# A decaying linear attention by halves of 256 tokens in a fused two-layer kernel

**Profiler page.** One profiled execution on the slowest core, in us unless ns is written; L12 is line 12 of the kernel. 1 busy time (PEld: TensorE's weight loads), 2 busy tenths in 40 slices (PEclk: granted clock), 3 DMA queues, 4 the chain that ended last, 5 costly groups with the idle time before them and its releaser, 6 DMA issues.

```text
span 971.8 us, 17598 instructions; the slowest of 8 cores (968.5 to 971.8 us)
## 1 busy us (share of the span) xinstructions
PE 950.8 (98%) x5071; PEld 459.8 (47%) x5071; DVE 640.8 (66%) x1150; ACT 480.1 (49%) x799; POOL 164.8 (17%) x214
## 2 busy tenths in 40 slices
PE   8999999999999999999899999999999999999997
PEld 4566445344454545444445444444444444444443
DVE  3253749383846647484677799978777777866665
ACT  3477644565646555454464555554444443223223
POOL 3113610322202333102002121110111100000000
PEclk9999999999999999999999999999999999999999
DMA  9989973637173443834988779998978785244312
GB/s 180 155 119 202 156 168 78 162 63 176 45 118 107 96 115 98 184 94 104 190 196 159 191 128 205 174 177 177 181 131 132 131 141 126 83 151 152 109 65 88
DMA packets 135772, 133.82 MB, mean 138 GB/s; under 512 B 84224, under 2 KB 113024, under 8 KB 132608
## 3 DMA queue, kind: packets, MB, share of 16 engines
q1 hardware_dynamic: 110816, 81.62, 34.0%
q0 software_dynamic: 24720, 50.88, 33.0%
q10 hardware_dynamic: 144, 0.20, 0.1%
HBM read 126.92 MB, written 31.46 MB: 163 GB/s over the span
## 4 chain that ended last, share of the span: by engine, by line
PE 89%; DVE 4%; DMA 2%; issue 2%; ACT 1%; POOL 0%; SPq 0%; DVEq 0%; ACTq 0%; POOLq 0%
PE pb L853 29%; PE pb L915 12%; PE pb L784 12%; PE pb L791 6%; PE pb L817 5%; PE pb L731 4%; PE pb L625 3%; PE pb L798 3%; PE pb L641 3%; PE pb L774 2%; PE pb L555 2%; DMA arena<-xT 2%; PE pb L726 1%; PE pb L716 1%; PE pb L812 1%
## 5 line engine op out<-in xcount | busy, mean ns | idle before, releaser
L853 PE MATMUL pb<-arena 128*128 128x512 f16 x1344 | 290.4, 379 | 0.0
L853 PEld LDWEIGHTS pb<-arena 128*128 128x128 f16 x1344 | 131.4, 98 | 158.4
L915 PE MATMUL pb<-arena 128*128 128x512 f16 (+2 forms) x696 | 145.7, 372 | 1.2 <-ACT arena L1194 1.1
L784 PE MATMUL pb<-arena 128*128 128x512 bf16 x512 | 122.9, 384 | 4.9 <-DMA arena<-arena 2.6
L1906 POOL TENSOR_TENSOR arena<-arena 128x512 f32<-128x512 f32 (+3 forms) x81 | 89.2, 1101 | 153.0 <-ACT arena L1083 150.1
L1257 DVE BATCH_NORM_STATS2 st<-arena 128x6 f32<-128x512 f32 x160 | 102.9, 685 | 10.1 <-DVE arena L1383 2.9
L915 PEld LDWEIGHTS pb<-arena 128*128 128x128 f16 x696 | 67.1, 98 | 79.9 <-issue 2.1
L1083 ACT ACTIVATE arena<-pb 128x512 bf16<-128x512 f32 (+2 forms) x144 | 78.4, 558 | 31.5 <-PE pb L625 20.7
L784 PEld LDWEIGHTS pb<-arena 128*128 128x128 bf16 x512 | 50.3, 99 | 64.7 <-issue 7.9
L1169 ACT ACTIVATE arena<-arena 128x512 f16<-128x512 f32 x72 | 45.2, 628 | 70.1 <-DVE arena L1498 70.1
L1287 DVE SCALAR_TENSOR_TENSOR arena<-arena,pb 128x512 f32<-128x512 f32 x48 | 32.7, 684 | 65.4 <-PE pb L817 62.2
(11 more groups left out here) (193 smaller groups left out, 1207.2 us busy)
## 6 DMA issues: line engine op xcount, KB each, us to landing
arena<-wgu POOLq DMA_DIRECT2D x24, 1024.0 KB, 11.1
arena<-x SPq DMA_DIRECT2D x7, 2048.0 KB, 9.6
x2d<-arena SPq DMA_DIRECT2D x32, 256.0 KB, 2.6
y<-arena SPq DMA_DIRECT2D x15, 512.0 KB, 2.9
arena<-xT POOLq DMA_DIRECT2D x6, 1024.0 KB, 25.4
hsd<-arena SPq DMA_DIRECT2D x12, 512.0 KB, 8.1
arena<-wdT POOLq DMA_DIRECT2D x12, 512.0 KB, 12.1
arena<-hsd SPq DMA_DIRECT2D x8, 768.0 KB, 8.2
```

What stands on the lines that cost most here:

```text
L784: mm = t.matmul(bank[:], M_s[:, ch, 128 * m:128 * (m + 1)], x2T[n % 2][:, ch, :], start=(ch == 0), stop=(ch == 7))
L853: mm = t.matmul(pb[bank][:], w[:, m, ch, :], x[:, ch, :], start=(first and ch == 0), stop=(ch == 3), skip_group_check=not first)
L915: mm = t.matmul(pb[bank][:, lo:hi], a[:, i // 2, i % 2, :], b[i][:, lo:hi], start=(first and i == 0), stop=(i == 11), skip_group_check=not ...
```

**Starting point.**

| | before |
|---|---|
| median of the timed runs | 972.62 us |
| the profiled execution, time | 973.34 us |
| its span on the slowest core | 971.8 us (the cores: 968.5 to 971.8) |
| TensorE busy | 950.8 us (98%) |
| VectorE busy | 640.8 us (66%) |
| ScalarE busy | 480.1 us (49%) |
| share of the chain of waits on TensorE | 89% |

**Task.**

```python
Q, K, V = X @ W_Q, X @ W_K, X @ W_V          # X: (4, 4096, 1024), f32
A = einsum('btc,bsc->bts', Q, K)
A = A * where(t >= s, 0.99 ** (t - s), 0)
out = swapaxes(A @ V, -2, -1).reshape(B, T, C)
...
x = layernorm(x + first_attention(x));  x = layernorm(x + mixture(x))
x = layernorm(x + out(x));              x = layernorm(x + silu_ffn(x))
```

**Patch.** Chunks 1 to 6 are done in halves of 256 tokens. New groups U (eight per chunk, at places 18 to 23 of the chunk) multiply the first 256 rows of the chunk into the state ahead of the output; VectorE adds them to the scaled `Tst`, ScalarE casts the sum to a second bf16 state `Sp2`, and the queries of the second half use `Sp2`, those of the first `Sp`. The T groups then take only the last 256 rows. Scores and their product with V stay inside each half. Two key tiles share one bank, so there are two A groups in place of four. Chunks 0 and 7 and all places of other work are as before. `Sp2` lies where `xTw[0]` was, and SyncE waits for the last output group of chunk 6 before the stores that follow.

```diff
@@ -54,6 +54,9 @@
 THIRD = (0, 1, 2, 4, 5, 6, 3, 7)
 SUMS_0, SUMS_1 = NP - 10, NP - 5
 TOKS = tuple(NP + i for i in (-4, -3, -2, -1))
+HALVED = (1, 2, 3, 4, 5, 6)
+U_AT = (18, 19, 20, 21, 21, 22, 23, 23)
+SP2_AT = (19, 20, 21, 22, 22, 23, 24, 24)
 WO_0 = (22, 22, 24, 29, 30, 34, 40, 48)
 LN1_0 = (25, 52)
 GATES = (32, 38, 43, 45, 48)
@@ -137,7 +140,7 @@
 
 def wo_at(w, i):
 
-    return base(w) + WO[i] + SH_W[w] if w else WO_0[i]
+    return base(w) + (WO)[i] + SH_W[w] if w else WO_0[i]
 
 
 def ln1_at(w):
@@ -225,11 +228,20 @@
     n, g = divmod(p - R0, NG)
     if not 0 <= n < NW:
         return keys
+    if g >= 16 and n in HALVED:
+        first = [("A", n, 1)] if g == 22 else [("V", n, g - 16)] if g < 20 else [("O", n, g - 24)] if g >= 24 else []
+        return keys + first + [("U", n, m) for m in range(8) if g == U_AT[m]] + (
+            [("A", n, 0)] if g == 20 else [])
     if g >= 16:
         return keys + [("VAO"[(g - 16) // 4], n, g % 4)]
     if g % 2 == 0:
         return keys + [("Q", n, g // 2)]
     return keys + ([("T", n - 1, g // 2)] if n else [])
+
+
+def key_tiles(n, i):
+
+    return [(i, 256), (i + 2, 512)] if n in HALVED else [(i, 512)]
 
 
 def r_order(end=NP):
@@ -334,6 +346,7 @@
         Vp = [at(o_qm + (8 + i) * KB, KB) for i in range(4)]
         AT = [at(o_qm + (12 + i) * KB, KB) for i in range(4)]
         Sp = at(o_qm + 16 * KB, 8 * KB).rearrange("p (c f) -> p c f", c=8)
+        Sp2 = at(o_x, 8 * KB).rearrange("p (c f) -> p c f", c=8)
         o_T = take(16 * KB)
         Tst = at(o_T, 16 * KB, F32).rearrange("p (c f) -> p c f", c=8)
         wqT_s = at(o_qm, 16 * KB).rearrange("p (c f) -> p c f", c=8)
@@ -500,7 +513,7 @@
         y4_half, nb_last = sem("y4_half"), sem("nb_last")
         act_own, gt_dve, gt_exp = map(sem, ("act_own", "gt_dve", "gt_exp"))
         idx_sb, gm_sb, bsel_sb = map(sem, ("idx_sb", "gm_sb", "bsel_sb"))
-        sp_sb = sem("sp_sb")
+        sp_sb, sp2_sb = sem("sp_sb"), sem("sp2_sb")
         x1T_ld, x2T_ld = map(sem, ("x1T_ld", "x2T_ld"))
         x3T_ld = [sem(f"x3T_ld{i}") for i in range(4)]
         x2_st, o_st = sem("x2_st"), sem("o_st")
@@ -731,6 +744,33 @@
                     t.matmul(r_ring.bank(("O", n, c))[:], Sp[:, ch, 128 * c:128 * (c + 1)], QmT[:, ch, :],
                              start=(ch == 0), stop=False)
 
+            def state_half(n, c, h):
+                key, q0, q1 = ("O", n, c), 256 * h, 256 * h + 256
+                bank = r_ring.bank(key)
+                if h == 0:
+                    r_ring.wait_free(t, key)
+                    new_bank(key)
+                for ch in range(NCH):
+                    t.matmul(bank[:, q0:q1], (Sp, Sp2)[h][:, ch, 128 * c:128 * (c + 1)], QmT[:, ch, q0:q1],
+                             start=(ch == 0), stop=False)
+                for i in (2 * h, 2 * h + 1):
+                    mm = t.matmul(bank[:, 128 * i:q1], Vp[i][:, 128 * c:128 * (c + 1)],
+                                  AT[i][:, 128 * i:q1], start=False, stop=(i == 2 * h + 1))
+                if h:
+                    r_ring.fills(mm, key)
+
+            def output_halved(n, c):
+                if c == 0:
+                    t.wait_ge(sp_sb, 8 * n)
+                    r_ring.wait_emptied(t, ("V", n, 0), ("V", n, 1), ("A", n, 0), ("A", n, 1))
+                    for c1 in range(3):
+                        state_half(n, c1, 0)
+                    t.wait_ge(sp2_sb, 8 * n)
+                    r_ring.wait_emptied(t, ("V", n, 2), ("V", n, 3))
+                if c == 2:
+                    state_half(n, 3, 0)
+                state_half(n, c, 1)
+
             def new_bank(key):
                 if r_ring.slot[key] == (2, 1):
                     t.wait_ge(rinv_sb, NSUM)
@@ -755,6 +795,9 @@
                 if key in (("O", 0, 0), ("O", 0, 1)):
                     if key[2] == 0:
                         first_o()
+                    return
+                if key[0] == "O" and key[1] in HALVED:
+                    output_halved(key[1], key[2])
                     return
                 r_ring.wait_free(t, key)
                 bank = r_ring.bank(key)
@@ -794,9 +837,10 @@
                     i = key[2]
                     if i == 0:
                         r_ring.wait_emptied(t, *[("Q", n, m) for m in range(8)])
-                    for m in range(NCH):
-                        mm = t.matmul(bank[:, 128 * i:512], x2T[n % 2][:, m, 128 * i:128 * (i + 1)],
-                                      QmT[:, m, 128 * i:512], start=(m == 0), stop=(m == 7))
+                    for i, q1 in key_tiles(n, i):
+                        for m in range(NCH):
+                            mm = t.matmul(bank[:, 128 * i:q1], x2T[n % 2][:, m, 128 * i:128 * (i + 1)],
+                                          QmT[:, m, 128 * i:q1], start=(m == 0), stop=(m == 7))
                 elif kind == "O":
                     c = key[2]
                     if n and c == 0:
@@ -813,9 +857,12 @@
                                       AT[i][:, 128 * i:512], start=(n == 0 and i == 0), stop=(i == 3))
                 else:
                     m = key[2]
-                    for i in range(4):
+                    if kind == "U" and m == 0:
+                        r_ring.wait_emptied(t, ("V", n, 0), ("V", n, 1))
+                    rows = (0, 1) if kind == "U" else (2, 3) if n in HALVED else (0, 1, 2, 3)
+                    for i in rows:
                         mm = t.matmul(bank[:], x2[n % 2][i][:, 128 * m:128 * (m + 1)], Vp[i],
-                                      start=(i == 0), stop=(i == 3))
+                                      start=(i == rows[0]), stop=(i == rows[-1]))
                 r_ring.fills(mm, key)
 
             proj_0()
@@ -1097,6 +1144,11 @@
                     for m in {(7, 16): (6, 7), (7, 18): ()}.get((n, g), ((g - 4) // 2,)):
                         r_ring.wait_emptied(s, ("T", n - 1, m))
                         s.activation(Sp[:, m, :], Tst[:, m, :], AF.Copy, scale=G512).then_inc(sp_sb, 1)
+                if n in HALVED:
+                    for m in range(8):
+                        if g == SP2_AT[m]:
+                            r_ring.wait_emptied(s, ("U", n, m))
+                            s.activation(Sp2[:, m, :], Tst[:, m, :], AF.Copy).then_inc(sp2_sb, 1)
                 if p == GATES[3]:
                     s.wait_ge(gt_dve, 9)
                     s.activation(lrow[:, 40:41], lrow[:, 40:41], AF.Exp).then_inc(gt_exp, 1)
@@ -1269,19 +1321,24 @@
                 elif kind == "A":
                     i = key[2]
                     r_ring.wait_filled(v, key)
-                    r_ring.empties(v.tensor_tensor(AT[i][:, 128 * i:512], bank[:, 128 * i:512],
-                                                   maskA[:, 0:512 - 128 * i], OP.mult), key)
+                    for i, q1 in key_tiles(n, i):
+                        a = v.tensor_tensor(AT[i][:, 128 * i:q1], bank[:, 128 * i:q1],
+                                            maskA[:, 0:q1 - 128 * i], OP.mult)
+                    r_ring.empties(a, key)
                 elif kind == "O":
                     c = key[2]
                     r_ring.wait_filled(v, key)
                     if n and c == 0:
                         v.wait_ge(o_st, 64 * n)
                     r_ring.empties(v.tensor_tensor(Ost[c], bank[:], colt, OP.mult), key)
-                elif kind == "T":
+                elif kind in ("T", "U"):
                     m = key[2]
                     r_ring.wait_filled(v, key)
                     if n == 0:
                         r_ring.empties(v.tensor_copy(Tst[:, m, :], bank[:]), key)
+                    elif kind == "T" and n in HALVED:
+                        v.wait_ge(sp2_sb, 8 * (n - 1) + m + 1)
+                        r_ring.empties(v.tensor_tensor(Tst[:, m, :], Tst[:, m, :], bank[:], OP.add), key)
                     else:
                         v.wait_ge(sp_sb, 8 * (n - 1) + m + 1)
                         r_ring.empties(v.scalar_tensor_tensor(Tst[:, m, :], Tst[:, m, :], G512, bank[:],
@@ -2036,7 +2093,7 @@
                     for j in range(4):
                         s.wait_ge(x2_sb, 4 * k + j + 1)
                         if k >= 2 and j == 0:
-                            r_ring.wait_filled(s, ("A", k - 2, 3))
+                            r_ring.wait_filled(s, ("A", k - 2, 1 if k - 2 in HALVED else 3))
                         src = x2[k % 2][j]
                         r0 = 512 * k + 128 * j
                         s.dma_start_transpose(out=x2T[k % 2][:, :, 128 * j:128 * (j + 1)],
@@ -2044,6 +2101,7 @@
                         s.dma_start(out=x2d[r0:r0 + 128, :], in_=src).then_inc(x2_st if k < 7 else x2_last, 16)
                         if k == 7:
                             ln3_load(j)
+            r_ring.wait_filled(s, ("O", 6, 3))
             for n in range(8):
                 ln3_tile(THIRD[n], n)
             for f in range(8, 12):
```

**Forecast.** TensorE was taken to bound the kernel where the change acts, with VectorE nearly as full. 972.6 - 15.6 (products saved) + 1.2 (narrow matmuls) + 7 (new TensorE idle time) = 965 us, range 957 to 974.

**After the run.** Slower: a run takes 0.91% more time than it did.

The changed kernel takes 981.25 us (980.15 to 982.28) against 972.57 us: a ratio of 1.0091, with an interval of 1.0071 to 1.0111. It is slower by 0.9%, where 965 us was forecast. Both dies ran at nearly full clock in these runs; in the last pair of experiments cores 0 to 3 were granted only 0.83 to 0.90 of it, so cores 4 to 7 are compared there, without the one run (980.7 us) in which theirs was lower too.

What follows compares the result with a forecast made beforehand.

Steps and rivals of the forecast that it cites:

- The saving in products: TensorE's score, V and state products: 12 matmuls of 512 columns fewer per chunk, 2.59 us, 15.6 us for six chunks.
- The cost of narrow matmuls: TensorE's narrower matmuls cost a little above their columns: 0.2 us a chunk, 1.2 us in all.
- The new idle time: TensorE idles around the output products as VectorE gains eight passes a chunk: 1.2 us per chunk, 7 us in all.
- the cover: First half of the state products, some 3 us, covers only in part VectorE's load beyond the stretch.
- The way named to the other side: VectorE and ScalarE deliver second state and next chunk's tokens 3 to 4 us late per chunk, clock falls: about 979 us.

Runs made afterwards that it cites:

- the last pair of experiments: Statistics passes of the first three layer norms cut to 64 of 512 columns, in the changed kernel (956.7 us) and the kernel before (964.5 us), cores 4 to 7.

**Why the prediction was wrong.**

**The saving in products: right.** Twelve matmuls of 512 columns fewer in each of six chunks, 15.6 us. The traces show it, moved a little: chunk 1 pays 0.9 us and chunk 7, with half of its state products gone, should have lost 3.5.

**The cost of narrow matmuls: right.** Put at 0.2 us a chunk, measured 0.22 to 0.27 in three chunks; a group of nine 256-column matmuls and one of 128 took 1.03 us, 1.025 by its columns.

**The new idle time: the step that failed.** For the eight passes a chunk that VectorE makes to add the first half to the state, it was put at 1.2 us a chunk, 7 us in all. On a core without any late load, TensorE's gaps grew by 16.3 us, 13.0 of them ended by a VectorE pass, and a fall of the clock to 0.51 and 0.64 over eight microseconds took 2.8 us more. Three things were wrong in it.

First, it reckoned VectorE's time as a sum over the stretch: 10.3 busy microseconds of 12, 5.5 added, the rest covered by the first state products. But VectorE took its passes in program order. Masks of 0.47 us, whose scores were ready at 427.9 us, stood behind new state passes, a residual pass and two statistics passes of the first layer and ended at 432.96; TensorE stood 1.58 us for them.

Second, the cover wasn't there for the masks. The new program waits for all of them ahead of its first state product, where the old one ran 16 state products (3.5 us) first.

Third, it looked only for what was added, while the passes that were there already used 3.62 and 3.90 of 4.00 us. With each new pass cut from some 0.68 to 0.22 us the kernel took 971.4 us, only 0.3% under the kernel before. Chunks 2 to 4 were then 1.3 to 2.0 us shorter than before, of 2.59 each, but chunks 5 to 7 were as long as before within 0.5 us. In the changed kernel chunk 7, which had no work added and 3.5 us less for TensorE, didn't get any shorter either (42.70 to 42.87 us): TensorE stood 4.3 us in it, where it had stood 1.3. One of these waits was for VectorE and three for ScalarE; ahead of the longest of the three ScalarE had itself stood 3.21 us for a layer norm's statistics from VectorE.

**The way named to the other side came true in size, not in its path.** It had the second state, and with it the next chunk's tokens, 3 to 4 us late in each chunk with the clock falling, for 979 us, and lay outside of the range. The lost time is 23.4 us in seven chunks, 3.3 us each, with the clock's fall in one of them. But in the changed kernel no state product waited for a cast of the second state, and nothing on that core for the next chunk's tokens; TensorE stood for masks and for PSUM banks that weren't empty yet. That the number comes so near is luck.

**The main cause.** VectorE's load, old and new passes together, in the stretch of the V, score and U products and in the layer norms beside it. With the statistics passes of the first three layer norms cut from 0.68 to 0.22 us in both kernels, and the new passes left whole, the change is worth -7.8 us (956.7 against 964.5 us, median span of four cores); with whole statistics passes it costs 5.7 us on the same four cores and 8.7 us on the slowest. TensorE's waits for the new passes fell from 3.8 to 0.6 us, though these passes were whole. Not the cause: ScalarE's casts, whose cut to 0.25 us each left the kernel at 982.8 us. The residual load that landed after 20.2 us held two cores for 3.6 us; it adds to the loss of the slowest cores but isn't the main cause, since a core without that wait lost 6.3 us (968.5 to 974.8). With that load on time the kernel took 983.7 us, but another wait, of 4.3 us for a load of tokens, had come, so what it costs by itself stays open. It also stays open how much the wait for all masks ahead of the state products costs: 2.7 us of TensorE's waits stand there, and no run put it back.

Even with short statistics passes 5.7 us of the 15.5 us saved didn't come on a core without late loads. Its trace has 2.5 us of gaps that were left and 1.2 us of narrow matmuls in them; the rest is in part how gaps are counted.

The Trainium skill (VectorE: DVE Perf Modes, Why PSUM operands drop a tier) says that an f32 pass with an operand in PSUM stays at the plain rate of one element per cycle. The trace agrees: such a state pass took 680 ns for 512 columns and 217 for 64, which is 1.03 ns a column, with some 150 ns besides.

The Trainium skill (Perfetto Trace Analysis, Identifying the Most-Contended Engine) has one find the bottleneck by occupancy, with a caution on TensorE's busy share; its next section adds that the engine can change over time. Here the share over the whole span, 98% for TensorE and 66% for VectorE, points to TensorE, and in the four-microsecond windows before the change TensorE was busy for 4.00 us and VectorE for 3.62 and 3.90.

**What to carry to other kernels.**

Before work is taken off the busiest engine in one stretch, read the second busiest in the same stretch, in windows of a few microseconds. Little slack there, here 1.7 of 12 us, is a warning and no exact bound: with the new passes short, the chunk it was read in still got 2.0 us shorter. Then go through the second engine's queue in order and ask what stands ahead of each pass that the first engine waits for. A change that trades the first engine's work for the second's needs the second's other work moved out in the same step. To tell such a cause, shorten the suspected passes in both kernels and compare the change's worth in each.

**What had not been expected of the hardware.**

A few short gaps close together were enough to lower the clock. On core 3 TensorE stood for 0.17, 1.26 and 1.58 us between 428 and 433 us, with little work between them, and the granted clock read 0.51 from 432 to 436 us. In chunks 1, 3 and 4 two gaps of 0.65 to 1.57 us, some four microseconds apart, left it at 1.00. The same gap can do either: in the kernel before, cores 3, 4 and 5 all stood 2.28 us ahead of chunk 1, and from 172 to 178 us the clock read 1.00 on core 3 and 0.72 on cores 4 and 5.

With a 1 MB load issued 52 us later a 3.6 us wait was gone, and one of 4.3 us for a load of tokens stood in another place. That the later load caused the second is not shown: the kernel before had a wait of that kind too, 2.6 us on its slowest core.
